# The products of a tile loop: read from PSUM by VectorE, with half of the activation scaling on ScalarE

## What was changed

VectorE adds both products to the residual with one operation that reads PSUM, multiplies by the row's scale and adds. The copies `y3` and `y4`, and GpSimd's two additions, go. ScalarE scales the second half of h. The transposes of the context operand get a place between the first two hidden chunks of TensorE, one step later, and the upper half of the bank `ps_t`; their copy on ScalarE comes after the third SiLU.

```diff
@@ GpSimd, step
-            if has(t, looped, -1) and (looped or t < NT):
-                n = t - 1
-                pool.wait_ge(y4_done, n + 1)
-                pool.sem_inc(added, 1)
-                pool.tensor_tensor(tile_of(n), tile_of(n), y4[:], ALU.add).then_inc(x4_done, 1)
-            if has(t, looped, 2) and not early:
-                n = t + 2
-                pool.wait_ge(biased, n + 1)
-                pool.wait_ge(y3_done, n + 1)
-                pool.sem_inc(added, 1)
-                pool.tensor_tensor(tile_of(n), tile_of(n), y3[:], ALU.add).then_inc(x3_done, 1)
@@ ScalarE
         def copy_for_context(n):
             act.wait_ge(t3_mm, n + 1)
-            act.activation(q3t[:].rearrange("p k t -> p (k t)"), ps_h[:, 0:D], ACT.Copy).then_inc(q3t_done, 1)
-
-        def scale_product(n, looped=False):
-            act.wait_ge(y3_mm, n + 1)
-            at_least(act, x3_done, n, looped)
-            act.activation(y3[:], ps_3[:], ACT.Copy, scale=y3_scale[:, 0:1]).then_inc(y3_done, 1)
+            if not isinstance(n, int) or n > 0:
+                act.wait_ge(y3_mm, n)
+            act.activation(q3t[:].rearrange("p k t -> p (k t)"), ps_t[:, D:2 * D], ACT.Copy).then_inc(q3t_done, 1)
+
+        def scale_hidden(n, looped):
+            act.wait_ge(h_abs_step, 5 * n + 5)
+            at_least(act, hq_done, 2 * n, looped)
+            act.activation(hq32[:, 1, :], h[:, 2:4, :].rearrange("p c d -> p (c d)"), ACT.Identity, scale=h_abs[:, 4:5],
+                           bias=const[:, 4:5]).then_inc(hq32_act, 1)
...
+            if last1:
+                scale_hidden(t - 1, looped)
             if now:
                 silu(t, 0, looped)
...
                 silu(t, 2, looped)
+            if next2 and (looped or t > 0):
+                copy_for_context(t + 2)
             if last1 and not shared:
                 copy_hidden(t - 1, 1)
...
-            if last1 and not shared:
-                n = t - 1
-                act.wait_ge(down_scale_done, n + 1)
-                act.wait_ge(y4_mm, n + 1)
-                at_least(act, x4_done, n, looped)
-                act.activation(y4[:], ps_4[:], ACT.Copy, scale=down_scale[:]).then_inc(y4_done, 1)
             if next1 and next2:
                 copy_for_hidden(t + 1)
-            if next2:
-                scale_product(t + 2, looped)
-            if next3:
-                copy_for_context(t + 3)
@@ TensorE, step
                 hidden(t, 0, looped)
-                if not looped and t == 0:
-                    transpose_for_context(2)
+                if has(t, looped, 2):
+                    transpose_for_context(t + 2)
                 hidden(t, 1, looped)
...
-                if looped or t != -1:
+                if not looped and t < -1:
                     transpose_for_context(t + 3)
@@ VectorE
         def add_context(n):
             dve.wait_ge(biased, n + 1)
-            dve.wait_ge(y3_done, n + 1)
-            dve.tensor_tensor(tile_of(n), tile_of(n), y3[:], ALU.add).then_inc(x3_done, 1)
+            dve.wait_ge(y3_mm, n + 1)
+            dve.scalar_tensor_tensor(tile_of(n), ps_3[:], y3_scale[:, 0:1], tile_of(n), ALU.mult, ALU.add).then_inc(x3_done, 1)
+
+        def add_expert(n):
+            dve.wait_ge(down_scale_done, n + 1)
+            dve.wait_ge(y4_mm, n + 1)
+            dve.scalar_tensor_tensor(tile_of(n), ps_4[:], down_scale[:], tile_of(n), ALU.mult, ALU.add).then_inc(x4_done, 1)
...
-                for half in range(2):
-                    at_least(dve, hq_done, 2 * t + half - 1, looped)
-                    dve.tensor_scalar(hq32[:, half, :], h[:, 2 * half:2 * half + 2, :].rearrange("p c d -> p (c d)"),
-                                      h_abs[:, 4:5], INT_MAGIC, ALU.mult, ALU.add).then_inc(hq32_done, 1)
+                at_least(dve, hq_done, 2 * t - 1, looped)
+                dve.tensor_scalar(hq32[:, 0, :], h[:, 0:2, :].rearrange("p c d -> p (c d)"), h_abs[:, 4:5], INT_MAGIC,
+                                  ALU.mult, ALU.add).then_inc(hq32_done, 1)
+            if last1 and (looped or t < NT):
+                add_expert(t - 1)
+            if has(t, looped, 2) and (looped or t >= 0):
+                add_context(t + 2)
```

More of the change, by code:

```diff
@@ L1487, in stages34 @@
     q3t = sb("s4_q3t", [P, KT, P], BF16)
-    y3 = sb("s4_y3", [P, D], F32)
     stats = sb("s4_stats", [P, 6], F32)
@@ L1511, in stages34 @@
     hqt = sb("s4_hqt", [P, 2, I4 // 2], BF16)
-    y4 = sb("s4_y4", [P, D], F32)
     context = core.stage[:, 0:MAT // 2].bitcast(BF16).rearrange("p (b k d) -> p b k d", b=E, k=KT)
@@ L1535, in stages34 @@
     y3_mm = sem("y3_mm")
-    y3_done = sem("y3_done")
     biased = sem("biased")
@@ L1553, in stages34 @@
     y4_mm = sem("y4_mm")
-    y4_done = sem("y4_done")
     x4_done = sem("x4_done")
@@ L1566, in stages34 @@
     hq32_done = sem("hq32_done")
+    hq32_act = sem("hq32_act")
     hq_done = sem("hq_done")
@@ L1666, in whole_numbers @@
         def whole_numbers(n, half, looped):
-            act.wait_ge(hq32_done, 2 * n + half + 1)
+            act.wait_ge(hq32_act if half else hq32_done, n + 1)
             at_least(act, h_mm, 2 * n + half - 1, looped)
@@ L1710, in first_steps @@
             scale_for_context(1)
-            act.wait_ge(prepared, PREPARED + 3)
-            scale_product(0)
             normalise(0)
@@ L1717, in first_steps @@
             copy_for_hidden(0)
-            scale_product(1)
         def step(t, looped=False):
@@ L1792, in transpose_for_context @@
             pe.wait_ge(q3_done, n + 1)
-            transposes(ps_h, q3, KT).then_inc(t3_mm, 1)
+            if not isinstance(n, int) or n > 0:
+                pe.wait_ge(q3t_done, n)
+            transposes(ps_t[:, D:2 * D], q3, KT).then_inc(t3_mm, 1)
         def transpose_hidden(n, half, looped):
@@ L1801, in transpose_hidden @@
             at_least(pe, hqt_done, 2 * n + half, looped)
-            if half == 0 and (looped or n + 3 < NT):
-                pe.wait_ge(q3t_done, n + 4)
             transposes(ps_h, hq[:, half, :], I4 // 2 // P).then_inc(h_mm, 1)
@@ L1824, in step @@
                 n = t - 1
-                at_least(pe, y4_done, n, looped)
+                at_least(pe, x4_done, n, looped)
                 for i in range(I4 // P):
@@ L1838, in step @@
                 pe.wait_ge(xq_done, n + 1)
+                if looped or n + 1 < NT:
+                    pe.wait_ge(q3t_done, n + 2)
                 transposes(ps_t, xq, KT).then_inc(t4_mm, 1)
@@ L1842, in step @@
                 pe.wait_ge(q3t_done, n + 1)
-                at_least(pe, y3_done, n, looped)
+                at_least(pe, x3_done, n, looped)
                 for k in range(KT):
@@ L1893, in hidden @@
                 dve.wait_ge(scales_done, 2 * t + 2)
-                at_least(dve, hq32_done, 2 * t, looped)
+                at_least(dve, hq32_done, t, looped)
+            if c == 2:
+                at_least(dve, hq32_act, t, looped)
             dve.scalar_tensor_tensor(h[:, c, :], ps_u[c % 2][:], up_scale[:], sg[:, c % 2, :],
@@ L1986, in step @@
             if last1:
-                at_least(dve, y4_done, t - 1, looped)
+                at_least(dve, x4_done, t - 1, looped)
                 if stats1:
@@ L2020, in step @@
                 dve.wait_ge(h_abs_step, 5 * t + 5)
-                for half in range(2):
-                    at_least(dve, hq_done, 2 * t + half - 1, looped)
-                    dve.tensor_scalar(hq32[:, half, :], h[:, 2 * half:2 * half + 2, :].rearrange("p c d -> p (c d)"),
-                                      h_abs[:, 4:5], INT_MAGIC, ALU.mult, ALU.add).then_inc(hq32_done, 1)
+                at_least(dve, hq_done, 2 * t - 1, looped)
[5 more added lines that the diff above has]
+                add_context(t + 2)
         def last_tile():
-            dve.wait_ge(hq32_done, 2 * NT)
+            dve.wait_ge(hq32_act, NT)
             dve.wait_ge(h_mm, 2 * NT - 2)
```

## The computation

```python
x = x + jnp.tanh(g_xattn[1]) * _L1_xattn_ref(_layernorm(x, axis=-1), ctx_2048, mask_Bx1xS2_ff0)
x = x + jnp.tanh(g_ffn[1]) * _L1_ffn_ref(_layernorm(x, axis=-1), L1_ffn_w_gate, L1_ffn_w_up, L1_ffn_w_down)

def _L1_xattn_ref(input, weight, bias):      # both operands rounded to fp8 by their largest entry
    x_dq = _fp8_quant_dequant(input)
    w_dq = _fp8_quant_dequant(weight)
    return jnp.einsum('bmk,bkn->bmn', x_dq, w_dq) + bias

def _qlinear(x, w):                          # ternary weights, activations in whole numbers by row
    wq, ws = _quant_weight(w)
    xq, xs = _quant_act(x)
    return jnp.einsum('bsi,oi->bso', xq, wq) * xs * ws
# _L1_ffn_ref: _qlinear(silu(_qlinear(x, w_gate)) * _qlinear(x, w_up), w_down), hidden width 2048
```

## The kernel as it stood

| what | value |
| --- | --- |
| time, median of 3 runs | 763.14 us (762.48 to 763.44) |
| the profiled execution's own time | 760.37 us |
| its span in the profile | 758.6 us |
| busy in the span: PE, DVE, ACT, POOL | 646.4, 599.1, 488.7, 387.5 us |
| the loop's first and last write of `s_h` (L1895) begin at | 535.7 and 744.7 us |
| busy from 640 to 660 us: PE, DVE, ACT, POOL | 18.58, 18.59, 16.36, 14.72 of 20 us |
| granted TensorE clock there | 1.00 |

### Profiler output for the unedited kernel

The page is one execution under the profiler, slowest core; times in us unless marked ns, Lnnn a source line. Parts: engine busy times, 40 slices in busy tenths (PEclk is TensorE's granted clock), DMA queues, the critical chain, the costliest instruction groups (busy, mean ns, idle before and its releaser), DMA issues. The chain is left out here.

```text
span 758.6 us, 11586 instructions
## 1 busy us (share of the span) xinstructions
PE 646.4 (85%) x3402; PEld 299.7 (40%) x3448; DVE 599.1 (79%) x1062; ACT 488.7 (64%) x740; POOL 387.5 (51%) x493
## 2 busy tenths in 40 slices
PE   0699999937996999879996999846899999999997
PEld 0245555413333433334442444312344444444443
DVE  7888888626784978688776888975999999999874
ACT  5378877704985478637853586114687878878873
POOL 3555676413553146522761277223477677677640
PEclk9899999977998999989998999988999999999999
DMA  6555975138855620444025310001000000000001
GB/s 249 166 155 168 288 206 133 51 123 236 207 167 166 202 77 28 126 152 167 2 83 166 112 55 30 1 8 48 1 15 16 28 14 28 14 14 28 14 15 42
DMA packets 23654, 72.05 MB, mean 95 GB/s; under 512 B 3000, under 2 KB 4024, under 8 KB 22968
## 3 DMA queue, kind: packets, MB, share of 16 engines
q1 hardware_dynamic: 18712, 57.32, 23.9%
q0 software_dynamic: 4896, 14.16, 6.7%
HBM read 62.29 MB, written 9.18 MB: 94 GB/s over the span
## 5 line engine op out<-in xcount | busy, mean ns | idle before, releaser
L1109 PE MATMUL s_ps_gu<-s_xt,gu 128*128 128x512 f16 x352 | 135.7, 386 | 6.1 <-DVE s_ps_gu L1237 3.0
L1110 PE MATMUL s_ps_gu<-s_xt,gu 128*128 128x512 f16 x352 | 135.2, 384 | 0.0
L1237 DVE TENSOR_TENSOR s_ps_gu<-s_ps_gu,gu_ratio 128x1024 f32<-128x1024 f32 x44 | 54.1, 1230 | 30.1 <-PE s_ps_gu L1110 30.1
L998 ACT ACTIVATE s_ps_gu<-s_ps_gu,gu_ratio 128x512 f32<-128x512 f32 x88 | 58.1, 660 | 19.6 <-PE s_ps_gu L1110 19.6
L1150 PE MATMUL s_ps_gu<-down_hi,s_hh 128*128 128x512 bf16 x167 | 65.7, 393 | 3.4 <-DVE resid L1341 2.6
L1151 PE MATMUL s_ps_gu<-down_lo,s_hh 128*128 128x512 bf16 x173 | 67.8, 392 | 0.5
L1152 PE MATMUL s_ps_gu<-down_hi,s_hl 128*128 128x512 bf16 x173 | 67.6, 391 | 0.2
L1786 PE MATMUL s_ps_g<-tern,s_xqt 128*128 128x512 fp8e4 x256 | 65.7, 379 | 1.0 <-ACT s_xqt L1702 0.9
L921 POOL CAST s_hh<-s_h 128x512 bf16<-128x512 f32 x44 | 40.3, 915 | 51.1 <-DVE s_h L1245 51.1
L1786 PE MATMUL s_ps_u<-tern,s_xqt 128*128 128x512 fp8e4 x256 | 65.7, 379 | 0.0
L1109 PEld LDWEIGHTS s_ps_gu<-s_xt,gu 128*128 128x128 bf16 x352 | 34.5, 98 | 72.8 <-ACT s_ps_gu L1003 17.4
(11 more groups left out here) (284 smaller groups left out, 1573.0 us busy)
## 6 DMA issues: line engine op xcount, KB each, us to landing
stage<-staged SPq DMA_DIRECT2D x52, 512.0 KB, 4.0
s_last_slot<-staged SPq DMA_DIRECT2D x12, 512.0 KB, 3.7
tern<-packed SPq DMA_DIRECT2D x11, 512.0 KB
stage<-ctx_t SPq DMA_DIRECT2D x4, 1024.0 KB, 10.0
out<-resid SPq DMA_DIRECT2D x16, 256.0 KB, 2.0
resid<-x SPq DMA_DIRECT2D x3, 1024.0 KB, 12.2
resid<-rows_after_experts POOLq DMA_DIRECT2D x3, 1024.0 KB, 13.2
tern<-packed SPq DMA_DIRECT2D x8, 352.0 KB
```

Source lines behind the costliest of these rows:

```text
L998: act.activation(ps_g[:, f % BANKS, :], ps_g[:, f % BANKS, :], ACT.Copy, scale=core.gu_ratio[:, f, k:k + 1])\
L1109: pe.matmul(bank, core.gu[:, cols], x_hi, start=(k == 0), stop=False, skip_group_check=True)
L1110: return pe.matmul(bank, core.gu[:, cols], x_lo, start=False, stop=True, skip_group_check=True)
L1237: dve.tensor_tensor(ps_gu[:, f % BANKS], ps_gu[:, f % BANKS], ratio, ALU.mult).then_inc(scaled_by_dve, 1)
```

## Timing with the edit

About level: a run takes 0.39% less time than it did.

The changed kernel took 757.23 us, the median of 20 runs (755.87 to 759.88), against 760.37 us of the kernel before in the same session; the ratio is 0.9961, 95% interval 0.9947 to 0.9974. So it is faster by 3.1 us, or 0.4%, little but clear of the noise. The profiled executions differ a little more, 754.8 us against 758.6 us of span.

The account below looks back on a forecast made before the run. The prediction took TensorE as nearly saturated, waiting about 0.57 us per tile on a chain through VectorE's statistics and GpSimd's shift. Some 0.4 us over about 14 tiles gave 763.1 - 5.6 = 757.5 us, range 751 to 765.

Parts of the forecast that it names:

- VectorE saves about 0.5 us per tile: At the tile's end, the one remaining scaling, without GpSimd's additions beside it, falls from 1.44 to about 0.85 us.
- The normalisation will be held by ScalarE itself and not by the shift: In the tile loop, ScalarE's worse order uses up its 0.4 us of idle time before the normalisation.
- ScalarE takes a scaling near 1.14 us: On ScalarE, this scaling replaces two copies of 0.69 us, leaving 0.24 us less work per tile.
- Some 0.4 us per tile over about 14 tiles: In the tile loop, only 0.4 of the possible 0.57 us per tile is gained, 5.6 us in all.
- The ends of the loop give nothing: Outside the about 14 gaining tiles, the loop's ends add no gain to the 5.6 us.
- the rival: ScalarE's queue from maximum to normalisation outgrows its 0.4 us idle; 0.4 us more per tile, 768.5 us; slower given 0.20.
- The shorter stretch reaches TensorE, up to its wait of 0.57 us: Shortening VectorE's tile end cuts TensorE's wait for the next tile's rounded operand, about 0.57 us per tile.

## Looking back

### Why the prediction was right in its direction and large in its size

The forecast was 757.5 us, a gain of 5.6 us, with a range of 751 to 765; measured were 757.23 us and, against the kernel before in the same session, a gain of 3.1 us. That the time itself came out so close is luck: the forecast set out from 763.14 us, where the kernel before took 760.37 us in that session, and this hid most of a gain that was 2.5 us too large.

**The main cause.** The gain comes from VectorE's stretch at the end of a tile. It was two scalings of the hidden activations h, slowed by GpSimd's two additions, which ran beside them: 1.25 and 1.76 us, 2.93 us together. It is now one scaling at 0.75 us and two products from PSUM at 0.74 us each. From the start of the scaling to the statistics of the next tile it was 3.70 us and is 3.10 to 3.20 us, and on these statistics hang GpSimd's shift (the operand that the normalisation adds) and the normalisation on ScalarE. With the two additions put back on GpSimd, writing tiles that nobody reads, the scaling took 1.27 us and the kernel 0.9995 of the time before: the whole gain was gone. With the second half scaled by VectorE again it was 0.9997. So both parts are needed, the undisturbed VectorE and the half that ScalarE takes; the copies that left ScalarE and the new place of the transposes are in both of these kernels and bring nothing by themselves. Even the kernel before shows the cause: in its last two tiles, where no addition was running when they began, its two scalings took 1.42 and 1.41 us together.

**"VectorE saves about 0.5 us per tile": right.** The statistics come 0.5 to 0.6 us sooner. The estimate from an operation of half the width, 0.85 us for the scaling, was 0.1 us too high, and the 1.44 us that it replaced is a mean of unlike operations, 1.25 and 1.76 us and a few of 0.75.

**"The normalisation will be held by ScalarE itself and not by the shift": right.** In the changed kernel the normalisation no longer waits for the shift, and ScalarE works without a pause for the 7.92 us ahead of it. With ScalarE's copy of the context operand's transposes moved from before the second hidden copy to behind the normalisation the kernel took 0.9895 of the time before, and a tile 13.21 instead of 13.54 us.

**"ScalarE takes a scaling near 1.14 us": too small.** It takes 1.242 us. The row it was read from has one operand by partition, the bias; the scaling has two, scale and bias. The Trainium skill, in ScalarE: Activation LUTs, section What ACT_TABLE_LOAD costs, puts each such operand at about 93 ns; the trace agrees roughly, with 1.242 against 1.136 us, 106 ns apart. The two copies that left took 0.687 us each, so ScalarE's work fell by 0.13 us per tile and not by 0.24.

**"Some 0.4 us per tile over about 14 tiles": the term that was mis-sized.** It was 0.31 us over 12 tiles, 3.8 us, which is the whole gain of the profiled execution. "The ends of the loop give nothing" held, but by cancelling: the loop's start came 0.6 us earlier, the step from tile 1 to tile 2 lost about 1.1 us, the next gained 0.5 us, and the end gave 0.1 us. Of the 0.5 to 0.6 us by which the statistics come sooner not even the forecast 0.4 arrived, since ScalarE's queue from its scaling to the normalisation, 7.92 us, then set the period.

**"ScalarE's queue from the maximum to the normalisation grows by more than its idle time": the rival, seen in one step.** In the middle of the loop the way from the scaling to the next normalisation shrank from 8.2 to 7.9 us. From tile 1 to tile 2 it grew from 7.1 to 8.2 us, since only one of VectorE's two scalings had been slowed there before. The rival's 0.4 us more per tile over 14 tiles make 768.7 us, not 768.5.

**"The shorter stretch reaches TensorE, up to its wait of 0.57 us": the wrong wait.** That wait for the rounded operand is unchanged at 0.55 us in the changed kernel. What TensorE no longer does is wait 0.3 us for the copy of the first hidden transposes, which ScalarE now begins 1.0 us after these transposes and not 1.3 us. TensorE was not the bound; a ring through the other engines (the chain of operations from one tile's normalisation to the next) set the period, and TensorE's waits only show where the ring meets it.

**What is left open.** In how many executions TensorE's clock falls between tile 1 and tile 2 is not known. The profiled execution, in which it fell, took 756.59 us, less than the median.

### What to carry to other kernels

When four engines are each 70 to 95% busy in a loop, write down the ring: the list of operations from one tile's normalisation to the next, with the hand-overs between engines, and do it for every engine's queue that the ring can pass through. Here the ring through ScalarE took 13.5 us, the one through VectorE and GpSimd about 13.1 us and TensorE's own list about 13.0 us (its period less its wait, an estimate), so a saving on one was cut off by the next; the shortest way to see which holds is the row whose releaser disappears. An operation that runs slower than its neighbours of the same shape is the first thing to look at: here a bias addition on GpSimd ran beside VectorE's maximum of two columns and stretched it from 0.16 to 0.87 us. Its place in time and not its amount of work cost this: moving it behind VectorE's scaling brought the changed kernel from 0.9961 to 0.9887 of the time before, more than the whole change.

### What the runs showed of the hardware

GpSimd's elementwise additions stretch some VectorE operations and leave others alone. The scaling of 128x1024 f32 in SBUF took 0.75 us alone, 1.25 us when a GpSimd addition ran on into its first 0.7 us (the next one began behind that), and 1.76 us when one ran on into its first 1.2 us. The maximum of two 128x1 columns, 0.16 us alone, took 0.87 us while GpSimd added the bias. The products read from PSUM were not touched (0.745 us without and 0.739 us with the additions), nor was the reduction over 1024 columns (1.22 us without and 1.21 us with GpSimd's subtraction and addition of 128x512 beside it). GpSimd pays as well: its addition that met the scaling took 1.69 to 1.72 us instead of 1.27, and its operation on one column that makes the shift took 0.38 us beside VectorE's rounding of 128x512 and 0.19 us beside a product from PSUM. The Trainium skill, in SBUF — State Buffer, section Who interferes with whom, states that VectorE and GpSimd share a pair of ports that one of them holds for a whole instruction while the other blocks, and that VectorE's operations with at most one input from SBUF outside the two-port modes do not take it. The numbers above agree with that.

A normalisation for which ScalarE stood waiting started 0.13 to 0.22 us after the end of GpSimd's shift, and the gap from shift to normalisation is therefore not all slack.

Between tile 1 and tile 2 of the changed kernel TensorE's clock fell, after a stretch in which TensorE was busy for 0.63 of 2 us, from 1.00 to 0.50 of its speed, and was back at 1.00 by 554 us; the kernel with the additions back had an emptier stretch in the same step (0.26 of 2 us) and stayed at 1.00. At the loop's start it had fallen once before, between 528 and 530 us, where TensorE was busy for 0.36 of 2 us; the kernel before had no TensorE work at all between 528 and 530 us and stayed at 1.00.
